# Phase 1 of a fused attention and FP4 feed-forward kernel: GpSimd's product two tasks ahead, scales three ahead, norm before Abs, Q stores before loads

### Which function is being tuned?

```python
xn = _layernorm(x)
q = elu(xn @ Wq.T) + 1;  k = elu(xn @ Wk.T) + 1;  v = xn @ Wv.T
kv_state = einsum('bhnd,bhne->bhde', k, v);  k_state = k.sum(axis=2)
attn_out = (q @ kv_state) / max(q @ k_state, 1e-6)
s = (attn_out + conv3(xn)) @ Wp.T + bp

def fp4_quant_dequant(x):                      # blocks of 16 along the last axis
    scale = maximum(max(abs(xb)) / 6, 1e-12)
    return GRID[searchsorted(MID, abs(xb / scale))] * sign * scale
gate = fp4_linear(xn, w_gate);  y = fp4_linear(xn, w_up)
out = x + s * silu(fp4_linear(silu(gate) * y, w_down))
```

### What does the change do?

In the slots of phase 1, GpSimd runs `output(w)` first and then `product(w + 2)`; before, it waited for the grid passes of task w, ran `product(w + 1)` and then `output(w)`. VectorE runs `front(w + 3)` after `moments` where it ran `front(w + 2)` before them, and its reciprocal waits for product w - 2, which reads the same scale buffer. ScalarE runs `norm` before `absolute`. On SyncE's queue the weight load of a slot stands behind the slot's weight store, x load and Q stores.

```diff
@@ sync1
                 for s in range(NSLOT):
                     g, sp = divmod(s, 12)
                     w = task_of(s)
-                    if w is not None:
-                        load_w(w + 4)
                     if task_of(s - 1) is not None:
                         store_wd(task_of(s - 1))
...
                             e.dma_start(out=qT_d[a, :, b, :], in_=qst[:, n % 3, :]).then_inc(q_st[n % 3], 16)
+                    if w is not None:
+                        load_w(w + 4)
@@ gpsimd1
                 product(LEAD)
                 output(LEAD - 1)
+                product(LEAD + 1)
                 for s in range(NSLOT):
                     g, sp = divmod(s, 12)
                     w = task_of(s)
                     if w is not None:
-
-                        e.wait_ge(wback, w + 1)
-                        if w + 1 < NW:
-                            product(w + 1)
                         output(w)
+                        if w + 2 < NW:
+                            product(w + 2)
@@ vector1, front
+                    if w >= 2:
+                        e.wait_ge(wy, w - 1)
                     e.reciprocal(brs[:, w % 2, 0:nb], bsc[:, w % 4, 0:nb]).then_inc(wfront, 1)
@@ vector1
                 front(LEAD + 1)
+                front(LEAD + 2)
...
-                    if w is not None and w + 2 < NW:
-                        front(w + 2)
                     if tile_of(s) is not None:
                         moments(tile_of(s))
+                    if w is not None and w + 3 < NW:
+                        front(w + 3)
@@ scalar1
                     w = task_of(s)
+                    if tile_of(s - 1) is not None:
+                        norm(tile_of(s - 1))
                     if w is not None and w + 1 < NW:
                         absolute(w + 1)
-                    if tile_of(s - 1) is not None:
-                        norm(tile_of(s - 1))
```

### What does the profiler show before the change?

One profiled execution on the slowest core, in us unless ns is written; L12 is line 12 of the kernel. 1 busy time (PEld: TensorE's weight loads), 2 busy tenths in 40 slices (PEclk: granted clock), 3 DMA queues, 4 the chain that ended last, 5 costly groups with the idle time before them and its releaser, 6 DMA issues.

```text
span 2066.6 us, 33471 instructions; the slowest of 8 cores (2060.3 to 2066.6 us)
## 1 busy us (share of the span) xinstructions
PE 1715.3 (83%) x10016; PEld 859.2 (42%) x10016; DVE 1530.9 (74%) x2712; ACT 794.4 (38%) x1202; POOL 643.5 (31%) x522
## 2 busy tenths in 40 slices
PE   1688778888885588889888888888988889888897
PEld 1234334334332244444444444444444444444444
DVE  6578777877883577777777777777777777777774
ACT  3355445545543233333333333333333333333332
POOL 5344444544542122222222222222222222222222
PEclk9799889999997799999999999999999999999999
DMA  9644343444335311112111121111111111111211
GB/s 201 144 137 123 103 134 113 130 129 122 107 92 154 79 42 47 47 42 72 43 47 47 50 64 46 43 47 53 61 47 47 42 55 59 47 47 42 72 32 42
DMA packets 147762, 157.49 MB, mean 76 GB/s; under 512 B 95617, under 2 KB 116097, under 8 KB 147330
## 3 DMA queue, kind: packets, MB, share of 16 engines
q1 hardware_dynamic: 140162, 146.95, 24.1%
q0 software_dynamic: 7424, 8.40, 2.8%
HBM read 124.40 MB, written 39.32 MB: 79 GB/s over the span
## 4 chain that ended last, share of the span: by engine, by line
DVE 29%; PE 18%; issue 12%; ACT 4%; POOL 3%; SPq 2%; DVEq 1%; ACTq 0%; DMA 0%; POOLq 0%
DVE bsc L856 6%; PE psG L1028 5%; PE psH L1031 5%; DVE hs L850 4%; DVE hs L871 4%; DVE bsc L859 3%; DVE brs L862 3%; PE psD L1070 3%; DVE hs L873 3%; ACT hs L960 3%; POOL hq L803 3%; PE psD L1115 2%; SPq L768 1%; DVE hs L864 1%; DVE xf L871 1%
## 5 line engine op out<-in xcount | busy, mean ns | idle before, releaser
L803 POOL TENSOR_TENSOR hq<-hs,bsc 128x512 bf16<-128x512 f32 x192 | 189.0, 984 | 836.9 <-DVE hs L873 836.9
L1070 PE MATMUL psD<-wdT,hqT 128*128 128x512 bf16 x1408 | 338.0, 381 | 24.3 <-DVE upd L898 24.3
L1028 PE MATMUL psG<-wgT,xqT 128*128 128x512 bf16 (+1 forms) x1536 | 348.7, 371 | 1.3 <-ACT xqT L974 1.3
L1031 PE MATMUL psH<-wuT,xqT 128*128 128x512 bf16 (+1 forms) x1536 | 335.8, 361 | 0.0
L952 ACT ACTIVATE zz<-hs 128x512 bf16<-128x512 f32 x192 | 114.2, 595 | 447.8 <-DVE hs L864 446.8
L850 DVE TENSOR_TENSOR hs<-hs,psH 128x512 f32<-128x512 f32 x192 | 123.4, 643 | 173.1 <-ACT hs L960 173.1
L1028 PEld LDWEIGHTS psG<-wgT,xqT 128*128 128x128 bf16 x1536 | 153.0, 101 | 164.1 <-issue 18.0
L1031 PEld LDWEIGHTS psH<-wuT,xqT 128*128 128x128 bf16 x1536 | 150.5, 98 | 154.5 <-issue 0.8
L309 POOL TENSOR_TENSOR ws<-ws,brs 128x1024 f32<-128x1024 f32 (+1 forms) x68 | 131.2, 1930 | 203.2 <-DVE ws L403 195.8
L1070 PEld LDWEIGHTS psD<-wdT,hqT 128*128 128x128 bf16 x1408 | 128.7, 98 | 150.4 <-issue 29.8
L960 ACT ACTIVATE hs<-psG 128x512 f32<-128x512 f32 x192 | 106.1, 552 | 174.0 <-PE psH L1031 168.8
(11 more groups left out here) (92 smaller groups left out, 2597.4 us busy)
## 6 DMA issues: line engine op xcount, KB each, us to landing
x_sb<-x SPq DMA_DIRECT2D x32, 512.0 KB, 5.2
xf<-x SPq DMA_DIRECT2D x32, 512.0 KB, 4.4
xres<-x SPq DMA_DIRECT2D x32, 512.0 KB, 3.6
out<-xres SPq DMA_DIRECT2D x64, 256.0 KB, 2.1
ws<-wg SPq DMA_DIRECT2D x22, 512.0 KB, 4.2
ws<-wu SPq DMA_DIRECT2D x22, 512.0 KB, 4.2
ws<-wd SPq DMA_DIRECT2D x16, 512.0 KB, 4.2
xnT_d<-xnT SPq DMA_DIRECT2D x8, 1024.0 KB, 8.2
```

Source lines behind the costliest of these rows:

```text
L803: e.tensor_tensor(dst.rearrange("p (b k) -> p b k", k=16), source(n).rearrange("p (b k) -> p b k", k=16), bsc2[:, n % 4, 0:nb].unsqueeze(2 ...
L1028: e.matmul(psG[m % 2][:, 0:w], xqT[:, j % 2, kc, :], wgT[:, kc, s0:s0 + w], start=(kc == 0), stop=(kc == KC - 1))
L1031: mm = e.matmul(psH[m % 2][:, 0:w], xqT[:, j % 2, kc, :], wuT[:, kc, s0:s0 + w], start=(kc == 0), stop=(kc == KC - 1))
L1070: mm = e.matmul(psD[:, 512 * h:512 * h + 512], hqT[:, m % 3, c, :], wdT[:, gk, 512 * h:512 * h + 512], start=(gk == 0), stop=(gk == DC - 1))
```

### What were the times without the change?

| what | us |
|---|---|
| median of 3 runs (lowest, highest) | 2062.61 (2062.13, 2063.96) |
| the profiled execution: time, span of its slowest core | 2068.18, 2066.6 |
| last matmul of phase 1 starts at | 642.65 |
| first transpose of phase 2 starts at | 664.64 |
| TensorE busy between 100 and 600 us (sum of ten 50 us windows) | 412.5 |
| VectorE busy in the same stretch | 389.1 |

### Faster or slower?

Change in run time: -3.2%.

The kernel after the change took 1998.72 us (median of 4 runs, 1995.56 to 1999.97) where the kernel before took 2063.07 us on the same chip (2062.13 to 2063.96). The ratio is 0.9682, 95% interval 0.9669 to 0.9694: 64 us less. Some executions on eight cores run several per cent longer on one die, whatever the kernel, and the times, ratios and savings given here leave those out. In the profiled execution the span of the slowest core is 1994.0 us.

A forecast was written before the change was run, and what follows sets the result against it. No engine was taken as full: waits passing from engine to engine held phase 1's loop, TensorE being fullest. The terms summed to 30 to 45 us off, about 38, giving 2025 us, range 1998 to 2048.

The forecast's parts named there:

- TensorE's waits for normalised tiles: Phase 1, 200 to 640 us: 56.0 us in 15 transposes, 3.7 us each; 25 to 35 us would go.
- norm's place ahead of Abs: ScalarE in phase 1: with norm first, the transpose read could start some 2.5 us earlier; elsewhere only about 1 us saved.
- ScalarE's waiting for products: Phase 1: 93.4 us, to go almost wholly with the product two ahead; most of it was off the path.
- fewer gaps would lift the clock only a little: TensorE in phase 1: granted clock, 0.96 in the window read, may rise a little; no separate saving given.
- the Q stores: VectorE's 41.6 us of waiting behind a weight load: over half to go, worth some 5 to 10 us.
- The way to the other side: Later weight loads stall VectorE before grid passes and evictions: 0.2 us net in 64 tasks, near 2075 us; slower 0.07.

### Why the prediction missed: right in direction, 26 us too small

**The main cause, measured.** The change took 64 us off 2063 us (ratio 0.9682). With the lookahead alone (GpSimd's product two tasks ahead, VectorE's block scales three ahead and behind the moments of the row tile) the kernel took 2014.4 us, ratio 0.9738, which is 54 us; norm ahead of Abs alone gave 17 us, the queue's order alone 16 us. Two things make the 54 us: 30 us are there with the product ahead while the block scales still stand ahead of moments (2036.4 us), and 24 us more come with moments ahead of them. What the 54 us are on TensorE, by the mean of six cores over phase 1's loop: its idle time fell from 97 to 59 us, since normalised tiles came sooner, and its busy time for the same matmuls from 468 to 452 us, since the granted clock rose from 0.93 to 0.96. With the whole change they are 49 and 448 us.

**Right: TensorE's waits for normalised tiles were the largest and would shrink by 1.5 to 2.5 us each.** Over the loop and without its first tile they fell from 67.7 to 26.7 us in 21 transposes, 1.95 us each, 41 us in all. I had counted 25 to 35 us, for the 15 waits of the stretch read, 440 of the loop's 565 us. The sum was called scaled to the loop, but 38 us is just the middle of 30 to 45 us; 1.5 to 2.5 us for each of 21 would have been 32 to 53 us.

**Wrong: that norm's place ahead of Abs would bring this, and that ScalarE's waiting for products was mostly off the path.** With norm ahead alone, those waits halved (67.7 to 33.8 us), but the time fell by 17 us only: TensorE then waited 15.4 us for the eviction of the row tile (none before) and 16.9 us for weight tiles (11.1 before), and ScalarE still waited 102.9 us for products. That the late product is behind these new waits too is argued from the order of ScalarE's and GpSimd's lists, not shown by a run. And with the whole change but Abs put back ahead of norm the kernel took 2006.5 us, ratio 0.9698: once the product is early, norm's place is worth about 3 us, not clear of the measurement, though Abs still waits 49.8 us for grid passes. I had given the gain to the wrong edit: I read both the 2.29 us that Abs waited for the product and the 0.84 us of Abs itself, and credited both to norm's place, not to the product's.

**Wrong: that fewer gaps would lift the clock only a little.** This is the term that was mis-sized, and it makes most of the miss. I had read the granted clock of one stretch, 0.96, where the loop's mean was 0.92 and single stretches of 50 us went down to 0.84. After the change it was 0.97, and TensorE's 2606 matmuls of the loop took 452.5 us where they had taken 474.1 us. That is between the slowest cores of the two; on core 4 in both it was 468.0 and 452.5 us. So 15 to 22 us of shorter matmuls, 20 us in the mean of six cores, came on top of the idle time saved, and that was 47 to 53 us, just above the whole forecast of 30 to 45 us. One place read in both kernels: behind a wait of 2.91 us eight matmuls took 3.15 us, and in the kernel after, with no wait there, 1.89 us. The levels are 1.2 and 2.4 GHz. The Trainium skill, page "TensorE: Matmul & The Clock Gate", section "What's actually happening", has it that the throttled state is the default and activity releases it. The traces of before and after agree (clock 0.92 to 0.97 with idle time from 91.2 to 44.6 us, slowest cores).

But not every closed gap paid twice. The queue's order alone took 15 us of idle time away and under 1 us of busy time; norm ahead alone took 5 us of idle time and 9 us of busy time. The clock went with the length of TensorE's waits for normalised tiles (mean wait of the slowest core, mean clock of all): 0.93 where they took 3.2 us each (before), 2.9 us (moments ahead alone) or 2.8 us (the queue's order alone), 0.94 with 2.5 us (the lookahead with the block scales first), 0.96 with 1.8 us (norm ahead alone, and the lookahead alone), and between 0.97 and 0.98 with 1.3 us (the whole change). No run changed this length and nothing else, so it is a reading and not a cause shown.

**Right in the waits, low in the gain: the Q stores.** I expected more than half of VectorE's 41.6 us of waits to go and 5 to 10 us of gain. They went from 45.8 to 8.2 us over the loop; the order was worth 16 us alone and about 9 us within the whole change (with the weight load first again: 2011.5 us, ratio 0.9727, intervals overlapping).

**The way to the other side did not come about.** In the changed kernel VectorE waited 3.9 us in all for weight tiles from DRAM in the loop.

**Why the place of the product matters and not only its being free.** With one wait removed from the kernel before, so that the product could start before the grid passes of the task ahead were done, the time was the same (ratio 1.0014, 0.9987 to 1.0041), although ScalarE's wait for products fell from 115.0 to 49.3 us. The product then met VectorE's second grid pass (1191 to 1878 ns) and the shift in front of norm (155 to 1720 ns), and its own mean went from 1875 to 2454 ns. It came just then because the reciprocal of the block scales, which releases it, stands straight ahead of the grid passes when the scales are two tasks ahead (it was the releaser in 35 of 62 cases, and in 53 of 62 with moments ahead of the scales too, where the second grid pass took 2174 ns and the ratio was 0.9931). In the changed kernel the scales are three ahead, the product runs right behind the output, while VectorE empties PSUM and takes moments, and its mean is 1892 ns, the second grid pass 1209 ns, the shift 135 ns. The wait in the kernel before had two effects, holding the product late and keeping it out of the way of the grid passes and the shift; the change drops the first and keeps the second. (The scaling of the block scales still meets GpSimd: 989 ns before, 967 ns after.)

**Still open.** Moments ahead of the block scales is worth 12 us alone and 24 us beside the lookahead. Of the 12 us between, some 8 are matmuls at a better clock (by the mean of six cores busy time falls by 2 us alone and by 10 us beside the lookahead); why the clock rises in the one and not in the other no run shows. Nor was the product two ahead run without the scales three ahead. The order of moments takes part of the collisions away in both (GpSimd's deviation has a mean of 1132 ns before, 814 ns with moments ahead alone, 780 ns after).

### What carries over to other kernels?

A wait that looks superfluous can be what keeps two engines from colliding: before taking it out, look at what the other engine runs at the new time, and choose a place where it works from PSUM or on one input. When a gap on TensorE closes, count its matmuls too: take the granted clock over the whole stretch, not over one window, and price the busy time at the better clock beside the idle time saved. It need not come: one edit here closed 15 us of idle time and left the clock at 0.93. Of edits that remove the same wait, each is worth most alone; their gains don't add up (87 us for three alone, 66 us together).

### What did the runs show of the hardware?

- A VectorE operation on one element per partition took 0.15 us alone and 1.72 us in the mean in the run where 26 of 27 met a GpSimd tensor_tensor (128x1024 or 128x768); each of the 26 ended as that one ended. The grid pass with two inputs in SBUF went from 1191 to 1878 and 2174 ns, GpSimd's own operation from 1875 to 2454 ns. The Trainium skill, page "GPSIMD Engine Reference", section "Key points", has contention with VectorE's instructions in a 2-port mode or with two SBUF inputs. The traces agree: VectorE's passes with one input in PSUM, which also ran beside GpSimd's work, had 681 ns (K) and 680 ns (Q) before and 679 and 675 ns in the run with the collision.
- The scaling of the block scales (128x64 or 128x48), one input, took 989 ns in the mean before, with GpSimd's product or output beside 48 of 61, and 409 ns in the run where the product met the grid passes instead. With nothing of GpSimd's beside it it took 0.20 us.
- GpSimd's pow of one element per partition took 1.44 us beside a grid pass of VectorE (17 of 18 such cases before; the other took 1.17 us) and 0.55 us without (all 9).
